# First normalised rows ahead of the context, weights ahead of context in the queue, and single signals for the last sums

### What is the reference?

```python
x = x + xattn(layernorm(x), ctx, mask, Wq, Wk, Wv, Wo)   # 2 x 128 rows of 1024; context 2 x 2048 rows of 512
#   q = text @ Wq   (16 heads of 128);  k, v = ctx @ Wk, ctx @ Wv   (8 heads)
#   scores -> masked softmax -> @ v -> @ Wo
x = x + ssm(layernorm(x), ...)                            # state space mixer
x = x + moe(layernorm(x), ...)                            # shared expert and 16 routed experts, 6 chosen
return x
```

### Which lines change?

Each half of x signals by itself, and its moments, deviation and normalised rows are made before those of the other half. The four context tiles that were turned and split ahead of the normalised rows now come behind them: the context is turned two tiles a unit in units 0 to 7 (before: four ahead, then two a unit in units 0 to 5). In the queue the first weights stand ahead of the context. The first head's key products follow units 10 to 13 in place of 8 to 11. At the end, each of the four banks of the last accumulation signals by itself, VectorE adds it when it is done, and every half row block is stored by itself.

```diff
-    x_in = sem("x_in")
+    x_in = [sem(f"x_in{b}") for b in range(BATCH)]
...
             for b in range(BATCH):
-                sp.dma_start(t.x_res[:, b, :], x[b]).then_inc(x_in, 16)
+                sp.dma_start(t.x_res[:, b, :], x[b]).then_inc(x_in[b], 16)
+            load_wq(0)
             load_ctx(0, 0)
+            load_wq(1)
             load_ctx(0, 1)
-            load_wq(0)
-            load_ctx(0, 2)
-            load_wq(1)
-            load_ctx(0, 3)
             load_wq(2)
             load_wq(3)
+            load_ctx(0, 2)
             load_mask(0)
-            for i in range(4, 2 * CH):
-                load_ctx(0, i)
+            for i in range(4, 2 * CH + 1):
                 load_wq(i)
-            load_wq(8)
+                load_ctx(0, i - 1)
+            load_wq(9)
+            load_wq(10)
             sp.wait_ge(ctx_turned, SB)
             load_wk(0)
             load_wv(0)
-            load_wq(9)
+            load_wq(11)
             load_wv(1)
-            for u in range(10, UNITS):
+            for u in range(12, UNITS):
                 load_wq(u)
...
-            for i in range(4):
-                hi_ctx(0, i)
             hi_wq(0)
...
             for u in range(UNITS):
+                if u < 8:
+                    hi_ctx(0, 2 * u)
+                    hi_ctx(0, 2 * u + 1)
                 if u + 2 < UNITS:
                     hi_wq(u + 2)
-                if u < 6:
-                    hi_ctx(0, 4 + 2 * u)
-                    hi_ctx(0, 5 + 2 * u)
                 copy_q(u)
...
-                if 8 <= u < 8 + CH:
-                    hi_k(0, (u - 8,))
+                if 10 <= u < 10 + CH:
+                    hi_k(0, (u - 10,))
...
-            def ln_moments():
-                dve.wait_ge(x_in, 16 * BATCH)
+            def ln_rows():
                 for b in range(BATCH):
+                    dve.wait_ge(x_in[b], 16)
                     for n in range(2):
                         ins = dve.bn_stats(...)
                     c_ln.link(ins)
                     dve.bn_aggr(...).then_inc(ln_var, 1)
-
-            def ln_rows():
-                for b in range(BATCH):
                     dve.wait_ge(ln_std, b + 1)
...
-            ln_moments()
             ln_rows()
-            for i in range(4):
-                lo_ctx(0, i)
             lo_wq(0)
             ln_low()
             lo_wq(1)
             for u in range(UNITS):
-                if u < 6:
-                    lo_ctx(0, 4 + 2 * u)
-                    lo_ctx(0, 5 + 2 * u)
+                if u < 8:
+                    lo_ctx(0, 2 * u)
+                    lo_ctx(0, 2 * u + 1)
...
-            for i in range(4):
-                turn_ctx(0, i)
             for n in range(4):
                 pe.wait_ge(ln_xn, n // 2 + 1)
...
             for u in range(UNITS):
-                if u < 6:
-                    turn_ctx(0, 4 + 2 * u)
-                    turn_ctx(0, 5 + 2 * u)
+                if u < 8:
+                    turn_ctx(0, 2 * u)
+                    turn_ctx(0, 2 * u + 1)
                 project_q(u)
-                if 8 <= u < 8 + CH:
-                    project_k(0, (u - 8,))
+                if 10 <= u < 10 + CH:
+                    project_k(0, (u - 10,))
...
+def accumulate_bank(pe, t, f, hi, lo, s, n, first, last):
+
+    rows, at = slice(n // 2 * SEQ, (n // 2 + 1) * SEQ), slice(n % 2 * HALF, (n % 2 + 1) * HALF)
+    return split3(pe, t.bank[n][:, :], [((hi[:, rows], lo[:, rows]), (f.w_hi[:, s, 2, at], f.w_lo[:, s, 2, at]))], first, last)
...
             for b in range(BATCH):
-                sp.wait_ge(y_ready, 2 * b + 2)
-                sp.dma_start(out[b], t.x_res[:, b, :]).then_inc(stored, 16)
-            sp.wait_ge(stored, 16 * BATCH)
+                for h in range(2):
+                    at = slice(h * HALF, (h + 1) * HALF)
+                    sp.wait_ge(y_ready, 2 * b + h + 1)
+                    sp.dma_start(out[b][:, at], t.x_res[:, b, at]).then_inc(stored, 16)
+            sp.wait_ge(stored, 16 * 2 * BATCH)
...
-            dve.wait_ge(summed, STEPS)
             for b in range(BATCH):
                 for h in range(2):
+                    dve.wait_ge(summed, STEPS + 2 * b + h)
...
+                if at.r is None and at.phase == STEPS - 1:
+                    for n in range(2 * BATCH):
+                        accumulate_bank(pe, t, f, f.a_hi[:, at.par, :], f.a_lo[:, at.par, :], at.par, n, False,
+                                        True).then_inc(summed, 1)
```

More of the change, by code:

```diff
@@ L652, in _ @@
                     ready_mask(0)
-                if 8 <= u < 8 + CH:
-                    lo_k(0, (u - 8,))
+                if 10 <= u < 10 + CH:
+                    lo_k(0, (u - 10,))
             lo_q(0)
@@ L762, in project_k @@
                     if h % KVH == 0:
-                        pe.wait_ge(ctx_lo, SB * (h // KVH) + 4 * c + 4)
+                        pe.wait_ge(ctx_lo, SB * (h // KVH) + (4 * c + 4 if h else SB))
                     if c >= 2:
@@ L953, in project @@
                              (t.xn_hi[:, k, :], t.xn_lo[:, k, :])) for k in range(KD)], True, True)
+def accumulate_bank(pe, t, f, hi, lo, s, n, first, last):
+    rows, at = slice(n // 2 * SEQ, (n // 2 + 1) * SEQ), slice(n % 2 * HALF, (n % 2 + 1) * HALF)
+    return split3(pe, t.bank[n][:, :], [((hi[:, rows], lo[:, rows]), (f.w_hi[:, s, 2, at], f.w_lo[:, s, 2, at]))], first, last)
 def accumulate(pe, t, f, hi, lo, s, first, last):
[L958 to L963, removed]
+    for n in range(2 * BATCH):
+        mm = accumulate_bank(pe, t, f, hi, lo, s, n, first, last)
     return mm
@@ L1939, in add_up @@
                 pe.wait_ge(act_lo, at.times(1, 1))
-                accumulate(pe, t, f, f.a_hi[:, at.par, :], f.a_lo[:, at.par, :], at.par,
-                           at.r is None and at.phase == 0, at.phase == STEPS - 1).then_inc(summed, 1)
+                if at.r is None and at.phase == STEPS - 1:
+                    for n in range(2 * BATCH):
+                        accumulate_bank(pe, t, f, f.a_hi[:, at.par, :], f.a_lo[:, at.par, :], at.par, n, False,
+                                        True).then_inc(summed, 1)
+                else:
+                    accumulate(pe, t, f, f.a_hi[:, at.par, :], f.a_lo[:, at.par, :], at.par,
+                               at.r is None and at.phase == 0, False).then_inc(summed, 1)
             def body(at):
```

### What did one profiled run look like?

One profiled execution on the slowest core, in us unless ns is written; L12 is line 12 of the kernel. 1 busy time (PEld: TensorE's weight loads), 2 busy tenths in 40 slices (PEclk: granted clock), 3 DMA queues, 4 the chain that ended last, 5 costly groups with the idle time before them and its releaser, 6 DMA issues. The chain is left out here.

```text
span 2000.0 us, 35207 instructions
## 1 busy us (share of the span) xinstructions
PE 1935.9 (97%) x13398; PEld 1784.5 (89%) x13398; DVE 1248.5 (62%) x2224; ACT 898.8 (45%) x1364; POOL 878.0 (44%) x448
## 2 busy tenths in 40 slices
PE   7999999899999987999999899999999999999998
PEld 6989889788988976999999798999999999999998
DVE  5353543545445366787887777666666666666664
ACT  4344434434344354555555444444444444444442
POOL 0111112111111223555555545666666666666664
PEclk9999999999999997999999989999999999999999
DMA  7311101311111133545597399999999999999990
GB/s 226 101 32 43 38 27 53 98 51 32 43 38 38 36 101 90 143 139 147 141 207 185 69 176 168 195 185 189 191 190 195 184 187 195 187 188 194 186 182 22
DMA packets 336308, 254.55 MB, mean 127 GB/s; under 512 B 52388, under 2 KB 327142, under 8 KB 336136
## 3 DMA queue, kind: packets, MB, share of 16 engines
q1 hardware_dynamic: 336136, 252.25, 60.6%
HBM read 251.14 MB, written 1.05 MB: 126 GB/s over the span
## 5 line engine op out<-in xcount | busy, mean ns | idle before, releaser
L1619 POOL TENSOR_TENSOR f_w_lo<-f_wt,f_w_hi 128x1024 fp32r<-128x1024 f32 x198 | 536.9, 2712 | 312.7 <-ACT f_w_hi L1615 308.6
L70 PE MATMUL bank<-t_xn_hi,f_w_hi 128*128 128x256 f32 (+1 forms) x2120 | 598.2, 282 | 5.2 <-issue 2.2
L71 PE MATMUL bank<-t_xn_lo,f_w_hi 128*128 128x256 f32 (+1 forms) x2120 | 595.0, 281 | 0.0
L72 PE MATMUL bank<-t_xn_hi,f_w_lo 128*128 128x256 f32 (+1 forms) x2120 | 594.7, 281 | 0.0
L70 PEld LDWEIGHTS bank<-t_xn_hi,f_w_hi 128*128 128x128 f32 (+1 forms) x2120 | 401.5, 189 | 12.0 <-issue 3.0
L71 PEld LDWEIGHTS bank<-t_xn_lo,f_w_hi 128*128 128x128 f32 (+1 forms) x2120 | 401.5, 189 | 5.1
L72 PEld LDWEIGHTS bank<-t_xn_hi,f_w_lo 128*128 128x128 f32 (+1 forms) x2120 | 401.3, 189 | 0.0
L1615 ACT ACTIVATE f_w_hi<-f_wt 128x1024 fp32r<-128x1024 f32 x297 | 314.1, 1057 | 81.3 <-DVE f_wt L1605 81.2
L1605 DVE STREAM_TRANSPOSE f_wt<-f_nat 128x512 f32<-128x512 f32 x396 | 245.7, 678 | 0.0
L1804 DVE TENSOR_TENSOR f_sgc<-bank,r_comb 128x256 f32<-128x256 f32 x99 | 42.0, 424 | 258.0 <-ACT bank L1720 253.3
L1720 ACT ACTIVATE bank<-bank 128x256 f32<-128x256 f32 x99 | 36.4, 368 | 336.8 <-PE bank L72 336.7
(11 more groups left out here) (304 smaller groups left out, 4153.1 us busy)
## 6 DMA issues: line engine op xcount, KB each, us to landing
f_nat<-in_L_ffn_w SPq DMA_DIRECT2D x352, 256.0 KB, 6.7
f_rows<-in_L_attn_in_proj_w SPq DMA_DIRECT2D x264, 128.0 KB, 2.9
m_nat_c<-in_L_attn_out_proj_w SPq DMA_DIRECT2D x32, 512.0 KB, 4.1
f_cols<-in_L_ffn_w SPq DMA_DIRECT2D x32, 512.0 KB, 11.3
f_rows<-in_L_ffn_w SPq DMA_DIRECT2D x32, 512.0 KB, 11.4
a_w_nat<-in_L_xattn_Wo SPq DMA_DIRECT2D x31, 512.0 KB, 3.7
f_cols<-in_L_ffn_w SPq DMA_DIRECT2D x32, 384.0 KB, 8.5
f_nat<-in_L_ffn_shared_w SPq DMA_DIRECT2D x44, 256.0 KB, 6.5
```

The source lines that it names most:

```text
L70: pe.matmul(out, sh, mh, start=first and i == 0, stop=False)
L71: pe.matmul(out, sh, ml, start=False, stop=False)
L72: mm = pe.matmul(out, sl, mh, start=False, stop=last and i == n - 1)
L1619: return eng.tensor_tensor(f.w_lo[:, at.par, w, :], f.wt[:, at.par, w, :], f.w_hi[:, at.par, w, :].bitcast(F32), ALU.subtract)
```

### How fast was the old version?

| | before |
|---|---|
| median of 3 runs | 2001.18 us |
| profiled execution: time, span | 2002.09 us, 2000.0 us |
| PE busy | 1935.9 us (97%) |
| DVE busy | 1248.5 us (62%) |
| ACT busy | 898.8 us (45%) |
| POOL busy | 878.0 us (44%) |
| DMA queue q1 | 252.25 MB, 60.6% of 16 engines |
| granted clock of TensorE, mean | 0.988 |

### What was predicted before the run?

The prediction took TensorE to bound the kernel: 2001.2 us less 3.3 at the start and 1.9 at the end gives 1996.0 us, range 1994.5 to 1998.3, with chance 0.78 of being faster by over 0.2%.

### Did it help?

The kernel needs nearly the same time, 0.29% less.

The changed kernel takes 1995.58 us (median of 11 runs, 1994.32 to 1996.2) against 2001.18 us (11 runs, 2000.14 to 2003.14): 5.6 us less, ratio 0.9971, 95% interval 0.9962 to 0.9979. The predicted 1996.0 us lies 0.4 us above it.

The account below looks back on a forecast made before the run.

Parts of the forecast that it names:

- a shorter start and a shorter end come off the time in full: Both ends of the kernel: time saved there lowers the total one for one, 3.3 us at the start, 1.86 at the end.
- the middle changes nothing: Middle of the kernel: nothing there changes TensorE's work, so no gain or loss was counted.
- TensorE works without a gap from the second unit (25.87 us) on: From the second unit at 25.87 us on: TensorE, which bounds the kernel, was said to have no gap.
- The start: 3.3 us predicted: Start of the kernel: 4.8 us of TensorE waits removed, less 1.5 us of new gaps, 3.3 us gained.
- The waits that were to go: Start: TensorE's 2.7 us for the context's low parts and 2.1 us for the normalised rows' low parts, 4.8 us in all.
- The new losses: Start: new TensorE gaps between the two halves of x and before the low parts, put at 1.5 us.
- A step that brought nothing: Start: VectorE begins on the first half of x somewhat before 8.28 us; no separate gain was given.
- with about 2 us to spare: First eight units: the queue must bring 1 MB a unit and seems to manage with about 2 us to spare.
- the feared 2003 us: First units, strongest opposing case: interleaved loads about a microsecond late, TensorE waits in six or seven units, 2003 us.
- The later key products: Key products moved to later units: they find their inputs ready; no gain in time was given.
- The end: 1.86 us predicted: Behind the last matmul: additions of 2.48 us shrink to one of 0.62 us, 1.86 us gained; last store half as large.
- The three hidden additions: End of the kernel: with single signals three of the four additions run under the matmuls, leaving one of 0.62 us.

### Why was the prediction right, and where its steps were off?

**The main cause.** TensorE bounds the kernel and has the same work before and after (1935.9 and 1936.8 us busy). The change takes away time in which it stood still at the two ends. With the start's edits alone the kernel took 1997.62 us against 2000.83 (3.21 us less), with the end's edits alone 1998.38 us (2.45 us less); together that is 5.66 us, and the whole change measured 5.6. The steps "a shorter start and a shorter end come off the time in full" and "the middle changes nothing" held, as closely as these runs can tell: each of the two gains is known to some 2 us. But the reason given, that TensorE works without a gap from the second unit (25.87 us) on, holds to some 130 us only. Of the 64.1 us without work of TensorE 14.6 lie ahead of that unit and 5.8 behind the last matmul; some 44 us of waits lie in the middle and stayed (some 42 us after), and the start's gain passed through them.

**The start: 3.3 us predicted, 3.2 measured.** The waits that were to go, 2.7 us for the context's low parts and 2.1 us for those of the normalised rows, are gone. The first unit was put at 16.3 us and starts at 16.38. VectorE sets it: it goes without a gap from the second half's rows to a 1.23 us split of the first weights and the 2.47 us of four low parts, which end at 16.23 us. TensorE's own turning of the first context pair, at its lower rate, ends only then too (14.49 us and 1.91 us). The second unit starts at 21.01 us in place of 25.87, 4.86 us earlier, and the four context tiles that moved behind it still cost two times 0.8 us; that leaves the 3.3 us.

The new losses, put at 1.5 us of waiting, were of another kind. TensorE waits for only 0.84 us, between the two halves. The rest is work at its lower rate: in the first unit nearly 0.9 us, as its first matmuls started 0.21 us apart and the later ones 0.12 (the unit took 3.8 us, 2.95 where all ran at the faster rate). That this comes near to the 1.5 us is luck, since with the same start it differs between executions.

**A step that brought nothing.** The prediction let VectorE begin on the first half of x before 8.28 us. It did, at 6.96, but with both halves awaited and their moments made first the kernel took 1995.21 us, the same as the changed kernel. There the first unit began 0.8 us later (17.17 us) and ran at the faster rate throughout, so that the second pair of context tiles was reached at 20.12 us, in the changed kernel at 20.21. What the early half is worth at an equal rate these runs do not separate.

**The loads.** The prediction took the queue to manage "with about 2 us to spare"; no row gives that figure. In the changed kernel's trace TensorE has no wait for a load in the first 75 us, and the feared 2003 us, loads that come late in six or seven units, did not come. But the spare time was smaller: in the trace of the start's edits alone, whose first unit ran at the faster rate and ended 1.1 us earlier, TensorE waited 0.50 us at 30.94 us for a context load. So the slow first unit hid how near the loads are to being late.

The prediction also took the order of the loads for a matter of bandwidth. With the old order of loads under the new order of work the kernel took 2025.22 us, as weights stood in the queue behind loads that waited for turned context; with the new loads under the old order of work it took 2006.89 us, as TensorE waited 7.74 us for the third context load. Both orders have to change together; either alone loses more than the change gains. That was not in the prediction. Before these two runs I expected about 2000 and 2001.5 us: in the first the late weights were counted in two units, and ScalarE waited for weights eleven times; in the second the wait was foreseen, and its length was not.

**The later key products.** The prediction said that they find their inputs ready. They do, but so they would have two units earlier: with that undone the kernel took 1995.32 us.

**The end: 1.86 us predicted, 2.45 measured.** The three hidden additions were counted, the smaller last store was named and given no price. By the traces it lands in 2.1 us after its issue in place of 2.8, which is about what was missing.

### What carries over to other kernels?

When one queue issues all loads, its order must follow the order in which the engines use the data, and a load that waits for a buffer holds up all behind it; change the two orders together. Where such a load waits for work that itself waits for a later load, as here, count the delay once in every round and not once. Ahead of an engine that works without a gap to the end, take out what it does not need for its first long stretch of work, and read the gain at the first long stretch of the same work behind it. At the end of a program, signal the last results one by one, and make the last store small.

### What did the runs show that was not expected?

TensorE's rate at the start differs from execution to execution of the same start. In the changed kernel it stood still for 0.84 us before 12.73 us and then worked without a gap, yet the rows at 16.94 and 17.16 us below are 0.21 us apart (256 columns in 0.21 us, 1.2 GHz, the lower of its two levels); from 18.42 us on it is 0.12 us. The view of busy time and clock by stretches gives a granted clock of 1.00 for 16.0 to 18.3 us, but the trace holds no record of that clock before 18.39 us, where the first one, at 1.00, begins. The timeline does show the rate:

```profile
16.94 0.41 PE L72 MATMUL bank<-t_xn_hi,a_v_lo 128*128 128x256 f32 x1
17.16 0.41 PE L70 MATMUL bank<-t_xn_hi,a_v_hi 128*128 128x256 f32 x1
...
18.42 0.28 PE L70 MATMUL bank<-t_xn_hi,a_v_hi 128*128 128x256 f32 x1
18.54 0.28 PE L71 MATMUL bank<-t_xn_lo,a_v_hi 128*128 128x256 f32 x1
```

With the same start and the end of before, the first record begins at 15.67 us, and the first unit ran at the faster rate from its first matmul on (timeline of that kernel):

```profile
16.12 0.36 PE L70 MATMUL bank<-t_xn_hi,a_v_hi 128*128 128x256 f32 x1
16.32 0.28 PE L71 MATMUL bank<-t_xn_lo,a_v_hi 128*128 128x256 f32 x1
16.43 0.28 PE L72 MATMUL bank<-t_xn_hi,a_v_lo 128*128 128x256 f32 x1
```

The Trainium skill, in "TensorE: Matmul & The Clock Gate" (Part 1), says that the number of slow matmuls at a start varies from run to run of one kernel; these two traces, of kernels with one and the same start, agree, with nine and none in the first unit.

The same shows once more at the first experts. From the first matmul of the router's logits to the first sum of the experts it takes 1169.1 - 1158.4 = 10.7 us in the changed kernel and 1173.2 - 1160.9 = 12.3 us in the kernel before. The new end with the old start has 10.7 us, the new start with the old end 12.3, which could speak for the new end. But two more kernels with both the new start and the new end, one that awaits both halves of x first and one with the key products two units earlier, have 12.3 us (1155.9 to 1168.2 and 1157.2 to 1169.5 us), so it belongs to no edit. The granted clock there is 0.50 in part of the stretch, 1165 to 1170 us before (first fence) and partly 1160 to 1165 us after (second fence); columns are PE, PEld, DVE, ACT and POOL busy, granted clock, DMA share, GB/s:

```profile
1165.00:1170.00 5.00, 5.00 (x25) 5.00 (x25) 1.26 (x3) 0.00 (x0) 1.36 (x1) 0.50 1.13 226
```

```profile
1160.00:1165.00 5.00, 5.00 (x33) 5.00 (x33) 3.71 (x6) 0.76 (x1) 3.03 (x1) 0.69 1.17 211
```

These 1.6 us are not all that differs in the middle: from the first products of values to the router's logits the changed kernel's execution took 0.7 us longer (1078.2 us, and 1077.5 before). The two together make up most of the 1.0 us by which the two profiled executions differ between start and end. What decides between 10.7 and 12.3 us was not tried.
